# Loading x and storing the output by one head a transfer, in a convolution and projection kernel

### What is the reference?

```
x: (32, 64, 1024) float32          # batch b, head h, time t
K[h] = 2 * Re(sum_n Ct[h,n] * exp(dtA[h,n] * l)), l = 0..1023
y = causal convolution of x with K along t (by FFT) + x * D[h]
x = x + y * (t < length[b])
x = x + x @ weight.T + bias + 0.5 * (x @ lora_A[labeler[b]]) @ lora_B.T
```

### What does the change do?

A group's x load, its output store and the last group's two-head pieces become one transfer per head, of 32 rows each. The semaphore counts follow.

```diff
@@ store_last
-            eng.dma_start(out[:, GH * g + 2 * i:GH * g + 2 * i + 2, start:end].rearrange("b h t -> h b t"),
-                          out_sb[2 * i * B:(2 * i + 2) * B, g % 2, start:end]).then_inc(s_store[g % 2], 16)
+            for h in (2 * i, 2 * i + 1):
+                eng.dma_start(out[:, GH * g + h, start:end],
+                              out_sb[h * B:(h + 1) * B, g % 2, start:end]).then_inc(s_store[g % 2], 16)
@@ load_x
-                sp.dma_start(x_tok[:, j, :], x[:, bass.ds(GH * g, GH), :].rearrange("b h t -> h b t")).then_inc(s_x_in[j], 16)
+                for h in range(GH):
+                    sp.dma_start(x_tok[h * B:(h + 1) * B, j, :], x[:, bass.ds(GH * g + h, 1), :]).then_inc(s_x_in[j], 16)
@@ store_out
-                def store(first, end):
-                    sp.dma_start(out[:, bass.ds(GH * g, GH), first:end].rearrange("b h t -> h b t"),
-                                 out_sb[:, j, first:end]).then_inc(s_store[j], 16)
...
-                    store(0, L)
+                    for h in range(GH):
+                        sp.dma_start(out[:, bass.ds(GH * g + h, 1), :], out_sb[h * B:(h + 1) * B, j, :]).then_inc(s_store[j], 16)
@@ waits
-            sp.wait_ge(s_x_in[0], 16)
+            sp.wait_ge(s_x_in[0], 16 * GH)
...
-                sp.wait_ge(s_store[j], 16 * (GROUPS // 2 + 3 * j))
+                sp.wait_ge(s_store[j], 16 * GH * (GROUPS // 2 + j))
...
-                    wait(act, s_store[j], 16 * pair)
+                    wait(act, s_store[j], 16 * GH * pair)
...
-                pe.wait_ge(s_x_in[j], 16 * uses_)
+                pe.wait_ge(s_x_in[j], 16 * GH * uses_)
```

### Where does the old version spend its time?

One profiled execution on the slowest core, in us unless ns is written; L12 is line 12 of the kernel. 1 busy time (PEld: TensorE's weight loads), 2 busy tenths in 40 slices (PEclk: granted clock), 3 DMA queues, 4 the chain that ended last, 5 costly groups with the idle time before them and its releaser, 6 DMA issues.

```text
span 437.1 us, 7664 instructions
## 1 busy us (share of the span) xinstructions
PE 398.6 (91%) x2745; PEld 391.7 (90%) x2745; DVE 290.2 (66%) x574; ACT 212.2 (49%) x353; POOL 72.6 (17%) x69
## 2 busy tenths in 40 slices
PE   0577896999899999999999999999999999999990
PEld 0567895999899999999999999999999999999990
DVE  6855785697778676867676777957786867372310
ACT  2746864656364435726382736353563546171200
POOL 2040120420303030212121211204030202020000
PEclk9998996999999999999999999999999999999997
DMA  5649810644433425161716152433525160601011
GB/s 99 205 117 252 303 60 20 201 144 168 130 140 131 157 89 198 55 224 61 214 72 198 72 166 111 138 139 118 168 93 193 56 226 15 216 29 44 4 51 42
DMA packets 24089, 55.97 MB, mean 128 GB/s; under 512 B 10496, under 2 KB 10760, under 8 KB 24072
## 3 DMA queue, kind: packets, MB, share of 16 engines
q1 hardware_dynamic: 23232, 55.40, 39.8%
q10 hardware_dynamic: 840, 0.34, 0.3%
HBM read 47.05 MB, written 8.68 MB: 128 GB/s over the span
## 4 chain that ended last, share of the span: by engine, by line
PE 74%; DVE 5%; DMA 3%; ACT 3%; issue 1%; SPq 0%; DVEq 0%; ACTq 0%
PE p_out L993 15%; PE p_out L994 14%; PE p_out L995 14%; PE p_conv L977 11%; PE p_conv L979 8%; PE p_conv L974 3%; PE p_conv L975 3%; DMA t_raw<-k_rows 3%; PE p_conv L959 2%; PE p_out L1017 2%; DVE t_sb L708 1%; PE p_k L986 1%; ACT L435 1%; PE p_k L1011 1%; DVE x_l L737 0%
## 5 line engine op out<-in xcount | busy, mean ns | idle before, releaser
L993 PE MATMUL p_out<-wt_h,x_h 128*128 128x400 f32 (+1 forms) x384 | 133.9, 349 | 5.2 <-DVE wt_l L895 4.0
L994 PE MATMUL p_out<-wt_l,x_h 128*128 128x400 f32 (+1 forms) x384 | 132.3, 344 | 0.0
L995 PE MATMUL p_out<-wt_h,x_l 128*128 128x400 f32 (+1 forms) x384 | 131.8, 343 | 0.0
L979 PE MATMUL p_conv<-u,t_sb 128*128 128x256 f32 (+7 forms) x512 | 121.4, 252 | 0.0
L708 DVE TENSOR_TENSOR t_sb<-t_raw,t_sb 128x1024 fp32r<-128x1024 f32 x64 | 93.5, 1496 | 36.1 <-ACT t_sb L455 36.0
L979 PEld LDWEIGHTS p_conv<-u,t_sb 128*128 128x128 f32 x512 | 98.9, 193 | 0.0
L977 PE MATMUL p_conv<-u,t_sb 128*128 128x384 f32 (+5 forms) x384 | 92.1, 313 | 0.0
L993 PEld LDWEIGHTS p_out<-wt_h,x_h 128*128 128x128 f32 x384 | 72.9, 190 | 6.2 <-DVE wt_l L895 4.2
L378 POOL TENSOR_TENSOR u<-xt,u 128x1024 fp32r<-128x1024 f32 x16 | 38.4, 2400 | 215.6 <-ACT xt L449 211.2
L977 PEld LDWEIGHTS p_conv<-u,t_sb 128*128 128x128 f32 x384 | 73.8, 192 | 0.0
L994 PEld LDWEIGHTS p_out<-wt_l,x_h 128*128 128x128 f32 x384 | 72.9, 190 | 0.0
(11 more groups left out here) (165 smaller groups left out, 456.8 us busy)
## 6 DMA issues: line engine op xcount, KB each, us to landing
t_raw<-k_rows SPq DMA_DIRECT2D x64, 512.0 KB, 10.6
x_tok<-in_x SPq DMA_DIRECT2D x16, 512.0 KB
out_x<-out_sb SPq DMA_DIRECT2D x15, 512.0 KB
t_raw<-in_L_cond_weight SPq DMA_DIRECT2D x4, 512.0 KB, 9.6
w_in<-in_L_cond_weight SPq DMA_DIRECT2D x2, 512.0 KB, 6.2
a_raw<-in_L_cond_lora_A SPq DMA_DIRECT2D x5, 128.0 KB, 6.2
out_sb<-in_L_cond_weight SPq DMA_DIRECT2D x1, 512.0 KB, 8.1
x_tok<-in_L_cond_weight SPq DMA_DIRECT2D x1, 512.0 KB, 8.8
```

The lines of the kernel that those rows point to most:

```text
L979: last = T.matmul(o, t_l, u_h, start=False, stop=(d == NB - 1))
L993: T.matmul(o, xh, wt_h[:, k, cols], start=(k == 0), stop=False)
L994: T.matmul(o, xh, wt_l[:, k, cols], start=False, stop=False)
L995: return T.matmul(o, xl, wt_h[:, k, cols], start=False, stop=(part == 0 and k == NB - 1))
```

### How long did it take before?

| what | us |
|---|---|
| time, median of 3 (441.3 to 443.12) | 441.44 |
| the profiled execution's own time | 439.15 |
| its span in the profile | 437.1 |
| TensorE busy (share of the span) | 398.6 (91%) |
| VectorE busy | 290.2 (66%) |
| ScalarE busy | 212.2 (49%) |
| all waits of TensorE from 100 us on | 1.4 |
| TensorE's wait for the first `x_tok`, up to 15.99 us | 7.8 |
| wait of the first convolution (line 974, at 35.49 us) for `t_sb` from VectorE | 5.2 |
| one issue of an x load on the sync queue, median | 0.60 |
| one issue of an output store on the sync queue, median | 0.64 |
| end of the last copy to `out_sb` (426.59 + 0.50) | 427.1 |

### What was predicted before the run?

The prediction took TensorE to set the pace for most of the run, with only the two ends not hidden: 441.4 - 6.0 (end) - 1.5 (start) = 433.9 us, between 430.5 and 438.0.

### What happened to the run time?

The edit saved 2.8% of the run time.

The time fell from 441.37 to 428.56 us (medians of four executions each). The ratio is 0.9717 (of the means), its 95% interval 0.9647 to 0.9788: faster. By the medians that is 12.8 us, and by the interval between 9.4 and 15.6 us. The forecast was 433.9 us with a range down to 430.5: the side was right, the gain was larger than the range held.

What follows compares the result with a forecast made beforehand.

Steps and rivals of the forecast that it cites:

- hidden behind TensorE: Middle groups: from 100 us TensorE sets the pace, so their loads and stores are hidden; no gain counted.
- the end: After the last copy: spreading the last stores over 16 engines shrinks the wait from 9.0 to about 3.0 us, 6.0 gained.
- the start: Before the first x: 16 engines bring x sooner, but most is given back; 1.5 us gained.
- two engines shared by both queues: Last stores: two heads outermost mean two DMA engines of 16, the same two for sync and scalar queues; share 0.13.
- a wait of 9.0 us: Sync queue's wait for the last store, to become about 2.5 us from issue plus 0.5 us for second issues.
- given back on the filter's chain: Start: the first convolution waits on the filter's chain on VectorE, where x does not act; 1.5 of 7.8 us counted.
- the only wait of TensorE after 100 us: From 100 us TensorE waits 1.4 us in all, taken to show that middle loads and stores are hidden.
- 3.6 us more of issuing: Each pass, sync queue: six more transfers cost about 3.6 us, absorbed since it waits 120.0 us for k_raw alone.
- The feared path to slower: Loop: three extra store issues, 1.9 us, delay t_raw in ten passes, costing 19 us, 454 us total; slower by over 0.5%: 0.04.

### Why the gain was larger than predicted

The main cause of the result is the number of DMA engines on which a transfer runs, and most of it lies behind the last copy. The stores of the last group had two heads outermost and ran on two of 16 engines (DMA share 0.13, some 50 GB/s); one head a transfer, 32 rows outermost, they are spread over more (0.30), and the time from the last copy to the end of the span fell from 10.0 to 2.9 us. With those stores changed alone the end was 2.9 us and the ratio 0.9867; with the same number of stores cut by columns, two heads still outermost, the end was 10.9 us, the share 0.13 and the ratio 1.0015; with four stores of whole rows after the last copy, 32 rows outermost, the end was 3.8 us with a share of up to 0.87.

The forecast was 433.9 us and the time 428.56, 5.3 us less. The step that failed is that all loads and stores between the two ends were held to be hidden behind TensorE and put at nothing: 1.24 us were won between the first projection, at about 50 us, and 106 us, where early stores stood ahead of `t_raw` loads. Two more terms were too small, the end (6.0 us, measured 7.1) and the start (1.5 us, measured 2.24). Together these are 3.1 us; the other 2.2 us lie between the traces and the medians.

The Trainium skill, page DMA: Bandwidth & Descriptors, section Why a DMA increments its semaphore by 16 and not by 1, says that a transfer issued by the sync or scalar engine uses the largest number of engines up to 16 that divides the slowest dimension of both of its sides, and the lowest-numbered ones. By it two heads give two engines, and both queues the same two; the share of 0.13 (2 of 16 is 0.125, where four would be 0.25) agrees.

Step by step, the forecast's steps and what was measured:

- That the end was set by two engines shared by both queues: right, and shown. Its size was off: the forecast set a wait of 9.0 us, counted from the last issue, against 3.0 us that included two issues. Counted alike, from the last copy, it was 10.0 against 2.9 us; the wait itself fell from 9.0 to 1.6 us. The store landed in 1.7 to 1.9 us where 2.5 was taken. The term was 7.1 us, not 6.0.
- That most of TensorE's 7.8 us wait for the first x would be given back on the filter's chain: right in kind, too small in size. The forecast held that x does not act on that chain. It does: the loads that wait for the first x were still under way when the first filter row was written; the row landed 5.0 us after its issue, and 1.5 us with the first x load alone changed; the first `t_raw` load came 5.1 and 2.9 us after that issue. By the trace it was the second x load, on about four of 16 engines (share 0.24), that was left under way; this was not tried alone. 1.5 us were counted; the trace after shows 2.24, and with the first load alone the last copy came 4.0 us earlier.
- That the middle groups' transfers are hidden: right from the second part of group 1 on, the second of the 16 groups (320.75 us before and after), and wrong ahead of it. The forecast drew the line at 100 us by TensorE's waits and left out the stretch from 52 to 106 us, where ScalarE waited for `t_raw` and TensorE's next work stood behind it. 1.24 us were won there; with the stores of the first 15 groups changed alone 1.5. Of the only wait of TensorE after 100 us, 1.4 us, which the forecast took as a sign that nothing was to be won, 0.3 us are left after the change, and 0.2 with these stores alone changed: it was a part of this delay.
- That each pass costs the sync queue 3.6 us more of issuing: wrong, and without effect. One pass before, then the same pass after, on the sync queue:

```profile
245.96 0.60 SPq L286 DMA_DIRECT2D x_tok<-in_x  x1
253.47 0.37 SPq L280 DMA_DIRECT2D k_rows<-k_raw  x1
254.13 0.64 SPq L297 DMA_DIRECT2D out_x<-out_sb  x1
255.56 4.68 SPq L293 DMA_DIRECT2D t_raw<-k_rows  x4
```

```profile
242.48 1.87 SPq L288 DMA_DIRECT2D x_tok<-in_x  x4
249.96 0.35 SPq L281 DMA_DIRECT2D k_rows<-k_raw  x1
250.59 1.83 SPq L304 DMA_DIRECT2D out_x<-out_sb  x4
253.10 2.19 SPq L295 DMA_DIRECT2D t_raw<-k_rows  x4
```

  The sums are 6.29 and 6.24 us. Four transfers of one head are issued in 1.8 to 1.9 us, and the `t_raw` issues behind them take 2.19 us instead of 4.68. The feared path to slower, a delay of `t_raw` by the extra issues, turned into its contrary. Its price was also added up wrong: 19 us on top of 433.9 are 452.9 us; the 454 that were named leave out the gain at the start.

By the trace the three terms are 7.1, 2.24 and 1.24 us, 10.6 together, where 7.5 were forecast. The medians differ by 12.8 us; the 2.2 us beyond the traces lie within the interval (9.4 to 15.6 us). The trace of before is of a quick execution. Four other runs do the same work as the kernel before up to the first projection; it began at 52.06, 53.61, 54.40 and 54.52 us in them, at a granted clock of 0.83, 0.71, 0.68 and 0.68 from 34 to 50 us, and at 51.85 us in the trace of before, at 0.89. With the last stores alone changed the last copy ended at 429.69 us; with the 10.0 us of the old end behind it that makes a span of 439.7, by estimate, and the spans of 25 more executions of the kernel before have a median of 439.6. So the gain at the start is likely to be larger than 2.24 us at the median, by about as much as is missing; that is not shown, as no trace of a median execution of before was kept.

### What carries over to other kernels?

Look at the outermost dimension of both sides of a transfer: with two heads it ran here on two of 16 DMA engines (share 0.13), with four heads on about four (0.24), with 32 rows on up to 0.87 of them. Look for a steady small fraction of this kind in the DMA share of a stretch where nothing else runs. Where the end of a program waits for its last store, or the start for its first load, cut the transfer so that the outermost dimension has many rows, not so that there are more transfers. A wait has to be priced from the same event on both sides, here the last copy, and a transfer that is itself hidden may still stand ahead of one that is not.

### What did the runs show of the hardware beyond that?

Issuing is not a fixed price: four `t_raw` loads of unchanged form took 4.68 us to issue behind a store on few engines, and 2.19 us behind four stores of 32 rows (2.35 with the stores of the first 15 groups alone changed). It is the stores that matter and not the x loads: the `t_raw` loads land in 6.0 us at the median with these stores alone changed, and in 10.5 with the x loads alone changed. That the queue is held by the crowded engines fits this, but was not tried by itself.

Once x comes early, TensorE's clock shows at the start. With the change TensorE did the first transposes early and then stood 7.23 us waiting for the coefficients; from 16 to 28 us the granted clock was 0.57, where before, with TensorE busy 11.24 of these 12 us, it was 1.00. With the first x load alone changed it was 0.72. After the change, then with the first load alone:

```profile
16.00:28.00 12.00, 7.14 (x42) 6.51 (x43) 10.84 (x33) 7.94 (x11) 3.61 (x4) 0.57 0.05 11
```

```profile
16.00:28.00 12.00, 7.12 (x47) 6.37 (x48) 10.84 (x33) 8.37 (x11) 3.62 (x4) 0.72 0.19 57
```

The last transposes of the weights that hold the first `t_raw` load, in the same order:

```profile
25.37 1.05 PE L1054 MATMUL p_out<-ident,t_raw 128*128 128x128 f32 x4
```

```profile
25.12 0.60 PE L1059 MATMUL p_out<-ident,t_raw 128*128 128x128 f32 x4
```

The first `t_raw` load was issued right behind them, at 26.50 and 25.81 us. The first projection came at 49.61 and 47.59 us; for the 1.3 us that were added on the way there, the rows show a clock of 0.92 and 1.00 from 34 to 50 us, but no run changed the clock alone. Why the clocks differ, with TensorE idle about as long in both, stays open.
